# Keeping the residual tiles of a fused sandwich layer in SBUF and normalising each half at once

## What was changed

The x of a half is no longer held: each tile of it is loaded twice, once for each of the first two passes, into two buffers each (`xld`, `xld2`). `mr_sb` moves to where the x of the half lay. x2 is kept in SBUF (`x2res`), besides being written to the stash. The third pass reads `x2res` and not the stash, and runs for each half right behind its statistics; the fence and the read-back are gone. Small buffers move to make room.

```diff
-    x_half = at("s_xhalf", (128, 16 * 512), F32,
-                nc.lookup_mloc(xp_all.tensor).addr)
+    mr_sb = at("s_mr", (128, 16 * 512), F32, nc.lookup_mloc(xp_all.tensor).addr)
+    xld = [at(f"s_xld{i}", (128, 512), F32, RW0 + 2048 * i) for i in range(2)]
+    xld2 = [at(f"s_xld2{i}", (128, 512), F32, WB0 + 2048 * i) for i in range(2)]
...
-    mr_sb = at("s_mr", (128, 16 * 512), F32, B3)
     z4_sb = at("s_z4", (128, 16 * 1024), BF16, B3)
+    x2res = at("s_x2res", (128, 16 * 512), F32, B2 + 32 * 1024)
...
     for hc in range(2):
         off = 512 * hc
-        t_xh = S.dma("sync", lambda e, off=off: e.dma_start(
-                         out=xh3[:, :, :], in_=x3[:, :, 1024 + off:1024 + off + 512]),
-                     writes=[r_xhalf])
         t_r1b = bcast(bc_a, r_bca, r1own[:, off:off + 512], r_r1own, [], 3)
         for mc in range(KC):
+            kk = mc % 2
             bank = 2 if mc % 2 == 0 else 5
+            t_xl = S.dma("sync", lambda e, mc=mc, kk=kk, off=off: e.dma_start(
+                             out=xld[kk][:],
+                             in_=x3[:, mc, 1024 + off:1024 + off + 512]),
+                         writes=[r_xld[kk]])
...
-            t_s = S.op("vector", lambda e, mc=mc, bcb_i=bcb_i: e.tensor_mul(
-                           bcb_i[:, :], x_half[:, 512 * mc:512 * (mc + 1)], bc_a[:, :]),
-                       reads=[r_xhalf, r_bca], writes=[r_bcb_i], waits=[t_xh, t_r1b])
+            t_s = S.op("vector", lambda e, kk=kk, bcb_i=bcb_i: e.tensor_mul(
+                           bcb_i[:, :], xld[kk][:], bc_a[:, :]),
+                       reads=[r_xld[kk], r_bca], writes=[r_bcb_i], waits=[t_xl, t_r1b])
...
         for k in range(KC):
             kk = k % 2
+            t_x2l = S.dma("sync", lambda e, k=k, kk=kk, off=off: e.dma_start(
+                              out=xld2[kk][:],
+                              in_=x3[:, k, 1024 + off:1024 + off + 512]),
+                          writes=[r_xld2[kk]])
...
             tx3 = S.op("vector", lambda e, k=k, kk=kk: e.tensor_add(
-                           x2t[kk][:], mr_sb[:, 512 * k:512 * (k + 1)],
-                           x_half[:, 512 * k:512 * (k + 1)]),
-                       reads=[r_mr, r_xhalf], writes=[r_x2t[kk]], waits=[tx2, t_xh])
+                           x2res[:, 512 * k:512 * (k + 1)],
+                           mr_sb[:, 512 * k:512 * (k + 1)], xld2[kk][:]),
+                       reads=[r_mr, r_xld2[kk]], writes=[r_x2r[k]], waits=[tx2, t_x2l])
...
-        ln4_toks.append((tF, tG))
-
-    S.fence()
-    for hc in range(2):
-        off = 512 * hc
-        s_r4, s_nm4 = 2 * hc, 2 * hc + 1
-        t_r4b = bcast(bc_a, r_bca, rows4[:, 512 * s_r4:512 * (s_r4 + 1)],
-                      r_rows4[s_r4], [ln4_toks[hc][0]], 3)
-        t_nm4b = bcast(bc_b, r_bcb, rows4[:, 512 * s_nm4:512 * (s_nm4 + 1)],
-                       r_rows4[s_nm4], [ln4_toks[hc][1]], 4)
+        t_r4b = bcast(bc_a, r_bca, row4(s_r4), r_rows4[s_r4], [tF], 3)
+        t_nm4b = bcast(bc_b, r_bcb, row4(s_nm4), r_rows4[s_nm4], [tG], 4)
         for k in range(KC):
             kk = k % 2
-            trl = S.dma("scalar", lambda e, k=k, kk=kk, off=off: e.dma_start(
-                            out=x2t[kk][:], in_=x2_st[k, :, off:off + 512]),
-                        writes=[r_x2t[kk]], waits=[r_x2st[k]])
-            tz1 = S.op("vector", lambda e, kk=kk: e.tensor_mul(
-                           x2t[kk][:], x2t[kk][:], bc_a[:, :]),
-                       reads=[r_bca], writes=[r_x2t[kk]], waits=[trl, t_r4b])
+            tz1 = S.op("vector", lambda e, k=k, kk=kk: e.tensor_mul(
+                           x2t[kk][:], x2res[:, 512 * k:512 * (k + 1)], bc_a[:, :]),
+                       reads=[r_x2r[k], r_bca], writes=[r_x2t[kk]], waits=[t_r4b])
             tz2 = S.op("vector", lambda e, k=k, kk=kk, off=off: e.tensor_add(
                            z4_sb[:, 1024 * k + off:1024 * k + off + 512], x2t[kk][:],
                            bc_b[:, :]),
```

More of the change, by code:

```diff
@@ L319, in build_program @@
                   nc.lookup_mloc(dA_b[0].tensor).addr)
-    x_half = at("s_xhalf", (128, 16 * 512), F32,
-                nc.lookup_mloc(xp_all.tensor).addr)
+    mr_sb = at("s_mr", (128, 16 * 512), F32, nc.lookup_mloc(xp_all.tensor).addr)
     assert (nc.lookup_mloc(rowsA.tensor).addr
-            >= nc.lookup_mloc(x_half.tensor).addr + 32 * 1024), "x_half overlaps rows"
+            >= nc.lookup_mloc(mr_sb.tensor).addr + 32 * 1024), "mr overlaps rows"
+    xld = [at(f"s_xld{i}", (128, 512), F32, RW0 + 2048 * i) for i in range(2)]
+    xld2 = [at(f"s_xld2{i}", (128, 512), F32, WB0 + 2048 * i) for i in range(2)]
     rh_tmp = at("s_rhtmp", (128, 1024), BF16, B1)
@@ L341, in build_program @@
     routerTbf = atb2("s_routerTb", (128, 128), BF16)
+    sel8_sb = atb2("s_sel8", (8, 8 * 128), F32)
+    cmb8 = atb2("s_cmb8", (8, 128), F32)
+    lgt_sb = atb2("s_lgt", (8, 1024), F32)
+    lgt_tm = atb2("s_lgttm", (128, 64), F32)
+    rt_m1 = atb2("s_rtm1", (128, 8), F32)
+    rt_t = atb2("s_rtt", (128, 8), F32)
+    rt_t2 = atb2("s_rtt2", (128, 8), F32)
+    comb_tm = atb2("s_combtm", (128, 8), F32)
+    outTbf = atb2("s_outTb", (96, 2048), BF16)
+    y_f = atb2("s_yf", (96, 1024), F32)
+    y_bf = atb2("s_ybf", (96, 1024), BF16)
+    rows4 = atb2("s_rows4", (1, 4 * 512), F32)
+    cast_bf = [at(f"s_castb{i}", (128, 512), BF16, WB0 + 4096 + 1024 * i) for i in range(2)]
+    cast_bf2 = [at(f"s_castb2{i}", (128, 512), BF16, WB0 + 6144 + 1024 * i) for i in range(2)]
+    x2t = [at(f"s_x2t{i}", (128, 512), F32, WB0 + 8192 + 2048 * i) for i in range(2)]
+    bc_b2 = at("s_bcb2", (128, 512), F32, WB0 + 12288)
+    o2[0] = max(o2[0], B2 + 32 * 1024)
+    M_SPILL0 = o2[0]
     xprojTbf = atb2("s_xprojTb", (96, 38), BF16)
@@ L355, in build_program @@
     wpsum_bf = atb2("s_wpsum", (1, 96), BF16)
-    sel8_sb = atb2("s_sel8", (8, 8 * 128), F32)
-    cmb8 = atb2("s_cmb8", (8, 128), F32)
-    outTbf = atb2("s_outTb", (96, 2048), BF16)
     inpTbf = atb2("s_inpTb", (128, 16 * 96), BF16)
@@ L363, in build_program @@
     selR_sb = atb2("s_selR", (128, 12 * 96), F32)
[L364 to L376, removed]
     B3 = B2 + 64 * 1024
@@ L380, in build_program @@
     xcb = [at(f"s_xcb{i}", (128, 16 * 512), BF16, B3 + 16384 * i) for i in range(2)]
-    mr_sb = at("s_mr", (128, 16 * 512), F32, B3)
     z4_sb = at("s_z4", (128, 16 * 1024), BF16, B3)
+    assert M_SPILL0 == B2 + 32 * 1024, f"O-live spill {M_SPILL0 - B2} > 32K"
+    x2res = at("s_x2res", (128, 16 * 512), F32, B2 + 32 * 1024)
     dbuf = [at(f"s_dbuf{i}", (128, 4096), BF16, B3 + 8192 * i) for i in range(2)]
@@ L813, in bcast @@
         return tb2
-    xh3 = x_half.rearrange("p (k t) -> p k t", t=512)
     ln4_toks = []
+    r_x2r = [Res() for _ in range(KC)]
+    r_xld = [Res(), Res()]
+    r_xld2 = [Res(), Res()]
     for hc in range(2):
         off = 512 * hc
-        t_xh = S.dma("sync", lambda e, off=off: e.dma_start(
-                         out=xh3[:, :, :], in_=x3[:, :, 1024 + off:1024 + off + 512]),
-                     writes=[r_xhalf])
         t_r1b = bcast(bc_a, r_bca, r1own[:, off:off + 512], r_r1own, [], 3)
         for mc in range(KC):
+            kk = mc % 2
             bank = 2 if mc % 2 == 0 else 5
+            t_xl = S.dma("sync", lambda e, mc=mc, kk=kk, off=off: e.dma_start(
+                             out=xld[kk][:],
+                             in_=x3[:, mc, 1024 + off:1024 + off + 512]),
+                         writes=[r_xld[kk]])
             def mm_op1(e, mc=mc, off=off, bank=bank):
@@ L862, in build_program @@
             tx3 = S.op("vector", lambda e, k=k, kk=kk: e.tensor_add(
-                           x2t[kk][:], mr_sb[:, 512 * k:512 * (k + 1)],
-                           x_half[:, 512 * k:512 * (k + 1)]),
-                       reads=[r_mr, r_xhalf], writes=[r_x2t[kk]], waits=[tx2, t_xh])
[L866 to L869, removed]
+                           x2res[:, 512 * k:512 * (k + 1)],
+                           mr_sb[:, 512 * k:512 * (k + 1)], xld2[kk][:]),
+                       reads=[r_mr, r_xld2[kk]], writes=[r_x2r[k]], waits=[tx2, t_x2l])
+            tst = S.dma("scalar", lambda e, k=k, off=off: e.dma_start(
+                            out=x2_st[k, :, off:off + 512],
+                            in_=x2res[:, 512 * k:512 * (k + 1)]),
+                        reads=[r_x2r[k]], waits=[tx3])
+            r_x2st[k] = tst
             cb4 = cast_bf if k % 2 == 0 else cast_bf2
             rc4 = r_cast if k % 2 == 0 else r_cast2
[L872 to L877, removed]
+            tca = S.op("scalar", lambda e, k=k, cb4=cb4: e.activation(
+                           cb4[0][:], x2res[:, 512 * k:512 * (k + 1)], AF.Copy),
+                       reads=[r_x2r[k]], writes=[rc4[0]], waits=[tx3])
+            tcb = S.op("scalar", lambda e, k=k, cb4=cb4: e.activation(
+                           cb4[1][:], x2res[:, 512 * k:512 * (k + 1)], AF.Square),
```

(1 more changed line is left out.)

## The computation

```python
def _L0_attn_ref(feat_patch, ...):
    residual = feat_patch
    x = layer_norm(feat_patch, ln_w, ln_b) @ in_proj_W.T
    x = silu(depthwise_conv1d(x) + conv_b)           # 96 channels
    y = ssm(x, ...)                                  # selective scan
    return y @ out_proj_W.T + residual

def _L0_ffn_ref(x, ...):
    logits = x @ router_weight.T                     # top 2 of 8, softmax
    shared = _mlp(x, sh_gate, sh_up, sh_down)        # 2048 -> 8192 -> 2048
    routed = _mlp(x, r_gate, r_up, r_down) * comb_w[:, None]
    return shared + routed

x = x + _layernorm(_L0_attn_ref(_layernorm(x), ...))
x = x + _layernorm(_L0_ffn_ref(_layernorm(x), ...))
```

## The kernel as it stood

| | |
|---|---|
| time, median of 3 | 2762.4 us (2760.65 to 2767.7) |
| profiled execution: time, span | 2787.32 us, 2785.7 us |
| busy share PE / DVE / ACT / POOL | 70% / 14% / 17% / 13% |
| stage of the change in the span | about 446 to 840 us |
| granted TensorE clock in it | 0.50 |
| PE, DVE busy in 765 to 842 us (third pass) | 4.33, 44.05 us |

### One profiled run, no edit

How to read it: one execution, slowest core, us unless ns; L and a number is a source line. 1 busy time by engine, 2 the same in 40 slices (tenths; PEclk the granted TensorE clock), 3 DMA queues, 4 the chain that set the end, 5 groups by cost and what they waited for, 6 DMA issues and landing times.

```text
span 2785.7 us, 27028 instructions; the slowest of 8 cores (2751.7 to 2785.7 us)
## 1 busy us (share of the span) xinstructions
PE 1943.1 (70%) x7719; PEld 783.6 (28%) x7719; DVE 397.0 (14%) x589; ACT 466.3 (17%) x802; POOL 355.3 (13%) x400
## 2 busy tenths in 40 slices
PE   4444533434404976999999999999788889988200
PEld 2111100000002432444444444444333333333100
DVE  0553342232352000000000000000000000000122
ACT  3333211232301111111111111111100000000100
POOL 1000000020200210222222222222100000000122
PEclk9555555555556998999999999999899997789655
DMA  6320001030131436344444444444344443333333
GB/s 102 52 31 0 0 0 61 4 118 1 63 114 35 76 85 142 68 77 78 78 78 78 77 76 76 76 76 76 76 91 91 91 91 71 81 84 76 106 136 128
DMA packets 67530, 203.23 MB, mean 73 GB/s; under 512 B 7420, under 2 KB 17789, under 8 KB 63302
## 3 DMA queue, kind: packets, MB, share of 16 engines
q0 software_dynamic: 38608, 124.49, 26.1%
q10 hardware_dynamic: 18432, 50.34, 5.0%
q1 hardware_dynamic: 10358, 26.68, 2.7%
HBM read 292.41 MB, written 33.55 MB: 117 GB/s over the span
## 4 chain that ended last, share of the span: by engine, by line
PE 65%; DVE 11%; DMA 10%; issue 6%; ACT 4%; POOL 3%; DVEq 0%; SPq 0%; ACTq 0%; POOLq 0%
PE pb L1119 16%; PE pb L1128 16%; PE pb L1173 5%; PE pb L1176 5%; PE pb L1188 4%; PE pb L1191 4%; DMA s_epf<-f_stash 3%; PE pb L1034 2%; PE pb L1043 2%; DVE s_xs L734 2%; PE pb L745 2%; DMA s_x2t<-x_stash 2%; DMA s_rdbuf<-Wrd 2%; POOL s_mr L858 1%; PE pb L1076 1%
## 5 line engine op out<-in xcount | busy, mean ns | idle before, releaser
L1119 PE MATMUL pb<-s_z,s_gbuf 128*128 128x512 bf16 x2048 | 465.2, 380 | 13.8 <-DMA s_ubuf<-Wu 13.8
L1128 PE MATMUL pb<-s_z,s_ubuf 128*128 128x512 bf16 x2048 | 462.9, 379 | 0.0
L1119 PEld LDWEIGHTS pb<-s_z,s_gbuf 128*128 128x128 bf16 x2048 | 200.9, 98 | 257.3 <-issue 17.3
L1128 PEld LDWEIGHTS pb<-s_z,s_ubuf 128*128 128x128 bf16 x2048 | 200.3, 98 | 241.7
L1205 DVE TENSOR_TENSOR s_fstg<-pb,s_frbuf 128x512 f32<-128x512 f32 x32 | 20.6, 686 | 1564.7 <-PE pb L1191 1564.7
L1140 POOL TENSOR_TENSOR s_h<-s_gs,s_us 128x512 bf16<-128x512 bf16 x128 | 147.2, 1150 | 679.8 <-ACT s_us L1137 679.8
L1173 PE MATMUL pb<-s_h,s_dbuf 128*128 128x512 bf16 x512 | 216.7, 423 | 16.8 <-issue 16.6
L1176 PE MATMUL pb<-s_h,s_dbuf 128*128 128x512 bf16 x512 | 215.4, 421 | 0.0
L1188 PE MATMUL pb<-s_h,s_dbuf 128*128 128x512 bf16 x512 | 200.8, 392 | 4.1 <-PE pb L1176 4.1
L1191 PE MATMUL pb<-s_h,s_dbuf 128*128 128x512 bf16 x512 | 200.9, 392 | 0.0
L1134 ACT ACTIVATE s_gs<-pb 128x512 bf16<-128x512 f32 x128 | 76.4, 597 | 379.6 <-PE pb L1119 360.5
(11 more groups left out here) (192 smaller groups left out, 1470.5 us busy)
## 6 DMA issues: line engine op xcount, KB each, us to landing
s_gbuf<-Wg POOLq DMA_DIRECT2D x64, 512.0 KB, 5.4
s_ubuf<-Wu POOLq DMA_DIRECT2D x64, 512.0 KB, 7.3
s_dbuf<-Wd POOLq DMA_DIRECT2D x32, 1024.0 KB, 9.2
s_xcb<-xT POOLq DMA_DIRECT2D x5, 2048.0 KB, 17.6
s_xhalf<-xT SPq DMA_DIRECT2D x2, 4096.0 KB, 16.8
x_stash<-s_x2t ACTq DMA_DIRECT2D x32, 256.0 KB, 2.0
s_x2t<-x_stash ACTq DMA_DIRECT2D x32, 256.0 KB, 2.6
fr_stash<-s_frstg ACTq DMA_DIRECT2D x16, 512.0 KB, 5.4
```

Source lines behind the costliest of these rows:

```text
L1119: i2 = e.matmul(pb[bg][:, :], gbuf[ib][:, 128 * k:128 * (k + 1)], z4_sb[:, 1024 * k + hof:1024 * k + hof + 512], start=(k == 0), stop=(k = ...
L1128: i2 = e.matmul(pb[bu][:, :], ubuf[ib][:, 128 * k:128 * (k + 1)], z4_sb[:, 1024 * k + hof:1024 * k + hof + 512], start=(k == 0), stop=(k = ...
```

## A guess before measuring

The prediction took no single engine as the bound, but a tile-by-tile chain across engines and what stands between its passes. 14 less, 23 more and 49.5 less made about 41 us less: 2721 us, range 2705 to 2745.

## Measured

Change in run time: -1.7%.

| | before | after |
|---|---|---|
| time, median of 10 | 2765.85 us | 2717.23 us |
| ratio, 95% interval | | 0.9826 [0.9809, 0.9843] |
| profiled execution, span of its slowest core | 2785.7 us | 2710.0 us |
| busy share PE / DVE / ACT / POOL | 70% / 14% / 17% / 13% | 71% / 15% / 17% / 13% |
| stage of the change: end of the scan's last VectorE instruction to last z tile | 445.2 to 839.8: 394.6 us | 443.6 to 786.9: 343.2 us |

The kernel became 48 us faster (0.0174 of 2766). The ratios, and the times of the experiments, leave out executions in which the cores of one die were granted a lower clock, and the two spans of the table should not be compared, since the one of before is of a core granted 0.793 where cores 0 to 5 had 0.80.

A forecast was written before the change was run, and what follows sets the result against it.

The forecast's parts named there:

- the first load: Start of the first half: the first add needs one 256 KB tile, not 4 MB of x; about 14 us less.
- between the halves: Passage from first to second half: statistics, normalising tiles and next broadcast exposed, 39.6 instead of 16.6; 23 us more.
- the end: From the last add to the last z tile: about 37 us instead of 86.6, without read-backs; 49.5 us less.
- 16 z tiles: Normalising tiles after a half's statistics: two VectorE instructions of 0.80 us each per tile, 25.6 us.
- The statistics and their broadcasts: After a half's last add: exposed for about 11.5 us, including one eviction of an estimated 0.6 us.
- The next broadcast: After the first half's normalising tiles: about 2.5 us, unable to start earlier as it overwrites the same buffer.
- the wait that went: Between the halves, before the change: the second load of x filled 16.62 us, which would go.
- The rival: x loads: all 64 exposed by 0.63 us each, 40 us come back, time 2761; no separate chance given.

## Looking back

### Why the prediction was right

The forecast was 2721 us by a sum of three terms (14 us less at the first load, 23 more between the halves, 49.5 less at the end, 41 in all); measured were 2717.2 us, 48 less. The mechanism was right, and the two terms that were off (between the halves and at the end) both made the gain too small: in the stage it is 51 us and not 41. That 2721 lies within 4 us of 2717 is in part luck, since it was counted down from a first median of 2762 and the kernel before came to 2766 in ten executions.

- **Main cause: the read-back.** Before, x2 went to DRAM and came back through two buffers for the last normalisation, and VectorE stood 32.2 us in 25 waits put down to those loads (of the first, 8.4 us, about 3.5 belong to the broadcasts, which are waited for at the same place when x2 comes from SBUF). The change reads x2 from SBUF. With the read-back alone put back, the kernel took 2748.9 us and not 2717.2: 31 of the 48 us (ratios 0.9939 and 0.9826).
- **It was latency.** Each load was issued only when both instructions of a tile had used its buffer, and then had the 1.40 us of the tile in the other buffer to land in; it took a median of 2.6. The kernel before with eight buffers instead of two, and the read-back kept, came to 2745.0 us against 2766: its pass fell from 71.4 to 49.0 us. So 23 us could be had without keeping x2 in SBUF.
- **The first load, predicted 14 us less.** The chain waited 16.79 us for 4 MB of x and now 2.91 us for its first 256 KB. From the two traces that is 13.9 us; with the one large load put back alone the kernel took 12 us longer (ratio 0.9869). The Trainium skill, Perfetto Trace Analysis, section DMA Optimizations, says that where the DMA engines are generally idle, splitting DMAs into smaller sections may let the overall task complete sooner; the trace agrees, with a first wait of 2.91 us against 16.79. The Trainium skill, DMA: Bandwidth & Descriptors, section Rules for kernel authors, asks for 1 MiB or more per DMA for the most bandwidth. The 256 KB pieces were still the better choice here: the first pass uses one tile in 5.03 us, and a piece landed in a median of 3.4 us.
- **Between the halves, predicted 23 us more, measured 15.8** (16.9 to 32.7 us). The idea was right: the statistics of the first half had run inside the wait for the second half's x, and now stand in the open with 16 z tiles (the normalised tiles that go to the matmuls behind). The size was off in four places. The 16 z tiles, put at 25.6 us, took 23.5: a tile was read as 1.6 us, twice the 0.80 us between the starts of its two instructions, but the next tile starts 0.61 us behind the second of them, 1.40 us in all (the first tile is 1.0 us slower, as it waits for its second broadcast). The statistics and their broadcasts, put at 11.5 us to the end of both broadcasts, took 9.1 to the first z multiply, which needs only one of them. The next broadcast, put at 2.5 us, cost 0.1: only its eviction overwrites the buffer, and that ran beside the last z instruction. And the wait that went was 16.9 us and not 16.6.
- **The end, predicted 49.5 us less, measured 54.** 86.6 us became 32.5 and not 37, by the same 9.1 us of statistics and 23.5 of z tiles. Of the 54 us, 23.5 are the z tiles of the first half, which now stand between the halves; the other 30.5 are the read-back.
- **The order is not a cause.** With the z pass moved behind both halves again, fence included, but reading SBUF, the kernel took 2713.9 us, with an interval that overlaps the change's. Against the change it has 26 us less between the halves and 23.5 more at the end, and its stage is 3 us shorter on every core; so the order of the change gained nothing by itself and may cost 3 us.
- **The rival, 40 us lost to exposed x loads, did not come.** Each tile of x is now loaded twice, 64 loads in all, for the pass that adds it to the attention output and for the one that forms x2. Both passes kept their length (83.2 us before and after for the first half's first pass, 53.1 for its second; the second half's first pass grew from 83.6 to 84.4), with the DMA engines busy 49% of the second pass of the second half where it had been 19%. Only one instruction of a tile reads the loaded x, so its buffer is refilled as soon as that is done and needed again two tiles later, about 5.4 us in the second pass and 9.4 in the first, longer than any of these loads took to land (4.9 us).

The sum of the traces: 13.9 less, 15.8 more, 54.0 less, 0.8 more, which is 51.3 us less in the stage; the whole kernel gained 48 with an interval of 43 to 53. The two parts put back singly make 31 and 12 us, 43 of 48. The intervals allow for the remainder of 5, but the traces also show where it can lie, though both parts put back together was not tried. VectorE waited twice for x in the kernel before, 18.2 and 10.1 us; with the large load put back into the change it waits only once, because the z tiles between the halves hide the second load. Small loads take the second wait away too: with them, x2 from SBUF and the z pass behind both halves as before, the passage between the halves is 6.7 us and not 16.9. Counted from the traces, the first load is worth 14 us, the second 10, the read-back 31, and the order takes 3 back: 52, and the stage lost 51.

One row of the new profile would mislead here. The chain puts 2% of the span on the loads of x, and says that the first matmul of most tiles in the first pass waited for one (start us, us, engine, line, tiles, [idle before, released by]); first the kernel after, then the one before:

```profile
467.73 0.58 PE L836 MATMUL pb<-s_ybf,s_outTb 96*128 96x512 bf16 x1 [0.63 <-DMA s_xld<-xT]
```
```profile
478.20 0.58 PE L828 MATMUL pb<-s_ybf,s_outTb 96*128 96x512 bf16 x1 [0.63 <-PE pb L780]
```

The idle time is the same 0.63 us, and the tiles follow each other every 5.03 us in both. The matmul does not use x at all. By the code it carries a wait for the constants, which were loaded at the start through the same queue and its semaphores; so the load that landed there last, it seems, got the name. A releaser is believed when the idle time changes with it.

### What to carry to other kernels

A tile read back from DRAM through two buffers costs a wait again and again when the work on the tile in the other buffer (1.40 us here) is shorter than a load takes to land (2.6 us); keep the tile in SBUF, or first try more buffers, which alone gained 23 us here. Where work waits for one large load at the start of a stage, load by tile: the first tile decides when the stage starts. When a wait is taken away, look for what had been running inside it, since that time comes into the open (16 us more between the halves here), and take the length of a repeated tile from the start of one to the start of the next, not from two instructions within it.

### What the hardware showed that was not expected

Two VectorE instructions of 0.69 us each make a tile of 1.40 us, though the second needs the result of the first. The second starts 0.79 us after the first, and the next tile's first instruction, which needs neither, starts 0.61 us after that, ahead of the recorded end. So an instruction that needs the result of the one in front started about 0.2 us later here than one that doesn't.

A store of 256 KB took a median of 2.0 us to land in the kernel before, where the second pass loads nothing, and 3.8 us beside loads of the same size (73 and 144 GB/s in the pass of the second half); the pass kept its 53.1 us all the same.
